# Gate and up matrices of a mixture of experts by one Winograd-Strassen level: seven quarter products for eight

### What does this kernel compute?

```
x = x + tanh(g_xattn) * cross_attention(layernorm(x), ctx)      # x: (8, 256, 512), float32
n = layernorm(x)                                                # 2,048 tokens of 512
weights = golden_weights(n @ Wr / temperature)                  # one weight per token and expert
gate = einsum('btd,edf->betf', n, Wg)                           # 8 experts, 512 x 512 each
up   = einsum('btd,edf->betf', n, Wu)
h    = silu(gate) * up
e_out = einsum('betf,efd->betd', h, Wd)
x = x + tanh(g_ffn) * einsum('bte,betd->btd', weights, e_out)
```

### What does the change do?

A step is now 1,024 tokens of one expert (16 steps). Gate, then up, is the product of a 2 by 2 matrix of token quarters (512 tokens by 256 inputs) with a 2 by 2 matrix of weight quarters, computed by seven products of quarters. Four sums of quarters of the tokens (S1 to S4) are formed once, in the attention's turns; four of each gate and up matrix (T1 to T4) by GpSimd for each expert, and all are split into high and low f16 parts. Each product fills two PSUM banks, and VectorE reads both in one instruction to form the result quarters (u2, u4, c22, c12, c21). GpSimd now makes the low parts of the weights and of h. The scale of h is taken from the scales of the weights, without finding its maximum. One f32 buffer of one matrix (`raw`) takes all weight loads in turn; gate and up rotate over three f16 slots, down has one. The sequence loops of all engines are unrolled, and the tiles of the first step that ran between the last turns of the attention are gone, but for the first product of gate. The edits inside the attention's turns are left out below.

```diff
+        def parts(m):
+            return (m + 1) // 3 * 7 + (0, 3, 6)[(m + 1) % 3]
+        def combos(m):
+            return ((m + 1) // 3 * 2 + (m + 1) % 3) * 4
+        def wslot(e, w):
+            return (2 * e + w) % 3
+        def slot_phase(g):
+            return 4 * (g // 2) + 2 + g % 2
...
+                sp.dma_start(acc[:, b * CT:(b + 1) * CT, :], x_v[b]).then_inc(x_loaded, 16)
 
             def load_in2(b):
-                wait_apart(sp, theta_mm, b)
-                wait_apart(sp, res_ready, b * CT)
...
+            def weight_sums(m):
+                before = combos(m - 1)
+                b11, b12 = raw[:, 0:2, 0:HF], raw[:, 0:2, HF:F]
+                b21, b22 = raw[:, 2:4, 0:HF], raw[:, 2:4, HF:F]
+                t1, t3, t2, t4 = (tw[:, i] for i in range(4))
+                pool.wait_ge(raw_scaled, m + 1)
+                if m:
+                    pool.wait_ge(w_high, parts(m - 1))
+                    pool.wait_ge(w_low, parts(m - 1))
+                nc.gpsimd.tensor_tensor(t1, b12, b11, ALU.subtract).then_inc(tw_done, 1)
+                nc.gpsimd.tensor_tensor(t3, b22, b12, ALU.subtract).then_inc(tw_done, 1)
+                pool.wait_ge(tw_done, before + 1)
+                nc.gpsimd.tensor_tensor(t2, b22, t1, ALU.subtract).then_inc(tw_done, 1)
+                pool.wait_ge(tw_done, before + 3)
+                nc.gpsimd.tensor_tensor(t4, b21, t2, ALU.subtract).then_inc(tw_done, 1)
+            def weight_low(m):
+                e, w = m // 3, m % 3
+                before = parts(m - 1)
+                if w == 2:
+                    pool.wait_ge(w_high, before + 1)
+                    nc.gpsimd.tensor_tensor(wdl[:], raw[:], wdh[:], ALU.subtract).then_inc(w_low, 1)
+                    return
+                h, l = woh[wslot(e, w)], wol[wslot(e, w)]
+                pool.wait_ge(w_high, before + 1)
+                nc.gpsimd.tensor_tensor(l[:, 0:2].rearrange("p o k n -> p (o k) n"), raw[:, :, 0:HF],
+                                        h[:, 0:2].rearrange("p o k n -> p (o k) n"), ALU.subtract).then_inc(w_low, 1)
+                pool.wait_ge(w_high, before + 2)
+                nc.gpsimd.tensor_tensor(l[:, 2], raw[:, 2:4, HF:F], h[:, 2], ALU.subtract).then_inc(w_low, 1)
+                pool.wait_ge(w_high, before + 3)
+                nc.gpsimd.tensor_tensor(l[:, 3:7].rearrange("p o k n -> p (o k n)"),
+                                        tw[:].rearrange("p o k n -> p (o k n)"),
+                                        h[:, 3:7].rearrange("p o k n -> p (o k n)"), ALU.subtract).then_inc(w_low, 1)
...
+            def hidden_low(s, k):
+                i, j = QUARTERS[k]
+                of = gt[:, gate_bufs(s)[3]] if k == 0 else ut[:, (2, 1, 0)[k - 1]]
+                pool.wait_ge(hh_ready, 4 * s + k + 1)
+                nc.gpsimd.tensor_tensor(quarter(hl, i, j), of, quarter(hh, i, j), ALU.subtract).then_inc(hl_ready, 1)
...
+            for s in range(STEPS):
+                e, odd = s // 2, s % 2
+                if s == 0:
+                    more_sums(NB - 1)
+                    weight_reduced(2)
+                    weight_low(2)
+                for k in range(2, 4):
+                    if s:
+                        hidden_low(s - 1, k)
+                if e + 1 < E and odd:
+                    weight_reduced(3 * e + 3)
+                    weight_sums(3 * e + 3)
+                    weight_low(3 * e + 3)
+                if e and not odd:
+                    weight_reduced(3 * e + 1)
+                    weight_sums(3 * e + 1)
+                    weight_low(3 * e + 1)
+                    weight_reduced(3 * e + 2)
+                    weight_low(3 * e + 2)
+                for k in range(2):
+                    hidden_low(s, k)
+            for k in range(2, 4):
+                hidden_low(STEPS - 1, k)
 
         def proj_w(which, k):
...
+            def weight_scaled(m):
+                par, w = m // 3 % 2, m % 3
+                act.wait_ge(w_scaled, m + 1)
+                nc.scalar.activation(raw[:], raw[:], ACT.Copy, scale=scale[:, par, w:w + 1]).then_inc(raw_scaled, 1)
+            def weight_high(m):
+                e, w = m // 3, m % 3
+                act.wait_ge(raw_scaled, m + 1)
+                if w == 2:
+                    if e:
+                        act.wait_ge(down_mm, 2 * e * TPS)
+                    nc.scalar.copy(wdh[:], raw[:]).then_inc(w_high, 1)
+                    return
+                h, g = woh[wslot(e, w)], 2 * e + w
+                if g >= 3:
+                    act.wait_ge(b_mm, 3 * (slot_phase(g - 3) + 1))
+                nc.scalar.copy(h[:, 0:2].rearrange("p o k n -> p (o k) n"), raw[:, :, 0:HF]).then_inc(w_high, 1)
+                nc.scalar.copy(h[:, 2], raw[:, 2:4, HF:F]).then_inc(w_high, 1)
+                act.wait_ge(tw_done, combos(m))
...
+            def p1_copy(n):
+                s, up = n // 2, n % 2
+                act.wait_ge(a_mm, 2 * n + 1)
+                if up:
+                    if s:
+                        act.wait_ge(hl_ready, 4 * s)
+                    act.wait_ge(w_coefs, 2 * (s // 2) + 1)
+                    nc.scalar.activation(ut[:, 0], ps_a[:], ACT.Copy, scale=up_coef[:, s // 2 % 2:s // 2 % 2 + 1]) \
+                        .then_inc(p1_copied, 1)
+                else:
+                    if s:
+                        act.wait_ge(hl_ready, 4 * s - 3)
+                    nc.scalar.copy(gt[:, gate_bufs(s)[0]], ps_a[:]).then_inc(p1_copied, 1)
+            def silu(s, k):
...
+                i, j = QUARTERS[k]
+                act.wait_ge(h_done, 4 * s + k + 1)
+                if s:
+                    act.wait_ge(down_mm, s * TPS)
+                of = gt[:, gate_bufs(s)[3]] if k == 0 else ut[:, (2, 1, 0)[k - 1]]
+                nc.scalar.copy(quarter(hh, i, j), of).then_inc(hh_ready, 1)
+            act.wait_ge(bias_loaded, 16 * BIAS_LOADS)
+            for i in range(-1, LAST_TURN + 1):
...
+            for s in range(STEPS):
+                e, odd = s // 2, s % 2
+                p1_copy(2 * s)
+                if s:
+                    hidden_high(s - 1, 3)
+                for k in range(4):
+                    silu(s, k)
+                if s == 0:
+                    sums_high(NB - 1, 0)
+                    sums_high(NB - 1, 1)
+                    act.wait_ge(route_z, 1)
+                    nc.scalar.activation(plane[:, 1], plane[:, 0], ACT.Exp, scale=-1.0).then_inc(route_exp, 1)
+                    weight_scaled(2)
+                    weight_high(2)
+                if e + 1 < E and odd:
+                    weight_scaled(3 * e + 3)
+                    weight_high(3 * e + 3)
+                if e and not odd:
+                    weight_scaled(3 * e + 1)
+                    weight_high(3 * e + 1)
+                p1_copy(2 * s + 1)
+                if s == 0:
+                    act.wait_ge(route_dist, 1)
+                    nc.scalar.activation(plane[:, 4], plane[:, 3], ACT.Exp, scale=-1.0 / 0.1).then_inc(route_exp, 1)
+                    nc.scalar.activation(plane[:, 5], plane[:, 3], ACT.Exp, scale=-1.0 / 0.3).then_inc(route_exp, 1)
+                if e and not odd:
+                    weight_scaled(3 * e + 2)
+                    weight_high(3 * e + 2)
+                for k in range(3):
+                    hidden_high(s, k)
+            hidden_high(STEPS - 1, 3)
...
+            def sum_of(n, ps, with_, to, done):
+                by = up_coef[:, n // 4 % 2:n // 4 % 2 + 1] if n % 2 else 1.0
+                nc.vector.scalar_tensor_tensor(flat(to), flat(ps[:]), by, flat(with_), ALU.mult, ALU.add).then_inc(done, 1)
+            def bufs(n):
+                if n % 2:
+                    return ut[:, 0], ut[:, 1], ut[:, 2]
+                t21, t12, t22, _ = gate_bufs(n // 2)
+                return gt[:, t21], gt[:, t12], gt[:, t22]
+            def u2(n):
+                t21, t12, t22 = bufs(n)
+                dve.wait_ge(b_mm, 3 * n + 1)
+                dve.wait_ge(p1_copied, n + 1)
+                sum_of(n, ps_b, t21, t21, u2_done)
+            def u4(n):
+                t21, t12, t22 = bufs(n)
+                dve.wait_ge(c_mm, 2 * n + 1)
+                dve.wait_ge(u2_done, n + 1)
+                if n % 2 and n > 1:
+                    dve.wait_ge(hl_ready, 4 * (n // 2) - 1)
+                sum_of(n, ps_c, t21, t12, u4_done)
+            def c22(n):
+                t21, t12, t22 = bufs(n)
+                dve.wait_ge(b_mm, 3 * n + 2)
+                dve.wait_ge(u4_done, n + 1)
+                if n % 2 and n > 1:
+                    dve.wait_ge(hl_ready, 4 * (n // 2) - 2)
+                sum_of(n, ps_b, t12, t22, c22_done)
+            def c12(n):
+                t21, t12, t22 = bufs(n)
+                dve.wait_ge(c_mm, 2 * n + 2)
+                sum_of(n, ps_c, t12, t12, c12_done)
+            def c21(n):
+                t21, t12, t22 = bufs(n)
+                dve.wait_ge(b_mm, 3 * n + 3)
```

(255 more changed lines are left out.)

706 lines of the change are left out of this document (315 added, 391 removed).

### What does the profiler show before the change?

How to read it: one execution, slowest core, us unless ns; L and a number is a source line. 1 busy time by engine, 2 the same in 40 slices (tenths; PEclk the granted TensorE clock), 3 DMA queues, 4 the chain that set the end, 5 groups by cost and what they waited for, 6 DMA issues and landing times.

```text
span 1210.0 us, 13842 instructions
## 1 busy us (share of the span) xinstructions
PE 1151.8 (95%) x5320; PEld 540.5 (45%) x5320; DVE 639.6 (53%) x1068; ACT 286.0 (24%) x349; POOL 81.2 (7%) x116
## 2 busy tenths in 40 slices
PE   4777988799999999999999999999999999999998
PEld 2444554344444444444444444444444444444443
DVE  2768986486435643465335533563366336633334
ACT  2336544313111311131112211131113111311110
POOL 0413341100000000000000000000000000000000
PEclk9897999899999999999999999999999999999999
DMA  2402100200200020002000200020002000000001
GB/s 87 174 35 70 52 1 2 105 1 1 105 1 1 1 105 2 1 1 105 1 1 1 105 1 2 1 105 1 1 1 105 1 1 1 1 1 1 36 35 70
DMA packets 22056, 39.65 MB, mean 33 GB/s; under 512 B 2672, under 2 KB 3312, under 8 KB 22000
## 3 DMA queue, kind: packets, MB, share of 16 engines
q1 hardware_dynamic: 20864, 38.29, 8.9%
q10 hardware_dynamic: 1136, 0.53, 0.2%
HBM read 34.62 MB, written 4.19 MB: 32 GB/s over the span
## 4 chain that ended last, share of the span: by engine, by line
PE 89%; issue 5%; DVE 4%; ACT 1%; POOL 1%; DMA 0%; POOLq 0%; ACTq 0%; DVEq 0%; SPq 0%
PE bank L1082 18%; PE bank L1083 18%; PE bank L1084 18%; PE bank L1102 9%; PE bank L1104 9%; PE bank L1103 9%; PE bank L995 1%; PE bank L1047 1%; PE bank L1005 1%; PE bank L958 1%; PE bank L983 1%; PE bank L962 1%; DVE wh L747 1%; PE bank L1014 0%; PE bank L1025 0%
## 5 line engine op out<-in xcount | busy, mean ns | idle before, releaser
L1082 PE MATMUL bank<-xh,wh 128*128 128x512 f16 x1024 | 389.7, 381 | 5.6 <-ACT silu L534 4.2
L1083 PE MATMUL bank<-xl,wh 128*128 128x512 f16 x1024 | 389.6, 380 | 0.0
L1084 PE MATMUL bank<-xh,wl 128*128 128x512 f16 x1024 | 389.5, 380 | 0.0
L644 DVE SCALAR_TENSOR_TENSOR hbuf<-bank,unscale,silu 128x512 f32<-128x512 f32 x128 | 96.1, 751 | 376.5 <-PE bank L1084 373.7
L534 ACT ACTIVATE silu<-bank,unscale 128x512 f32<-128x512 f32 x128 | 87.8, 687 | 613.9 <-PE bank L1084 613.8
L1102 PE MATMUL bank<-wh,hh 128*128 128x512 f16 x512 | 194.1, 379 | 0.8 <-DVE acc L900 0.8
L1103 PE MATMUL bank<-wl,hh 128*128 128x512 f16 x512 | 194.0, 379 | 0.0
L1104 PE MATMUL bank<-wh,hl 128*128 128x512 f16 x512 | 194.0, 379 | 0.0
L1082 PEld LDWEIGHTS bank<-xh,wh 128*128 128x128 f16 x1024 | 100.6, 98 | 128.8 <-ACT silu L534 4.7
L1083 PEld LDWEIGHTS bank<-xl,wh 128*128 128x128 f16 x1024 | 100.5, 98 | 121.9 <-issue 2.6
L1084 PEld LDWEIGHTS bank<-xh,wl 128*128 128x128 f16 x1024 | 100.5, 98 | 121.8 <-issue 1.6
(11 more groups left out here) (130 smaller groups left out, 647.8 us busy)
## 6 DMA issues: line engine op xcount, KB each, us to landing
wraw<-in_L_ffn_Wg_dram SPq DMA_DIRECT2D x8, 1024.0 KB, 5.3
wraw<-in_L_ffn_Wu_dram SPq DMA_DIRECT2D x8, 1024.0 KB, 7.6
wraw<-in_L_ffn_Wd_dram SPq DMA_DIRECT2D x8, 1024.0 KB, 10.4
acc<-in_x_dram SPq DMA_DIRECT2D x8, 512.0 KB, 4.6
out_dram<-acc SPq DMA_DIRECT2D x16, 256.0 KB, 2.0
wh<-in_ctx_dram SPq DMA_DIRECT2D x7, 512.0 KB, 3.5
wh<-in_ctx_dram ACTq DMA_DIRECT2D x1, 512.0 KB, 4.4
gamma<-in_L_xattn_ln_gamma_dram SPq DMA_DIRECT2D x1, 256.0 KB, 5.9
```

The costliest lines, as they stand in the source:

```text
L644: nc.vector.scalar_tensor_tensor(hbuf[:, f], ps_up[f % 2][:], unscale[:, WEIGHTS + par, 1:2], silu[:, f % 2], ALU.mult, ALU.mult).then_inc ...
L1082: nc.tensor.matmul(ps[f % 2][:], a, xh[:, k, tok], start=(k == 0), stop=False)
L1083: nc.tensor.matmul(ps[f % 2][:], a, xl[:, k, tok], start=False, stop=False)
L1084: last = nc.tensor.matmul(ps[f % 2][:], b, xh[:, k, tok], start=False, stop=(k == KD - 1))
```

### What were the times without the change?

| what | value |
|---|---|
| time, median of 3 (lowest to highest) | 1215.73 us (1213.79 to 1216.37) |
| span of the profiled execution | 1210.0 us |
| TensorE matmul busy (PE) | 1151.8 us, 95% |
| VectorE busy (DVE) | 639.6 us, 53% |
| ScalarE busy (ACT) | 286.0 us, 24% |
| GpSimd busy (POOL) | 81.2 us, 7% |
| chain that ended last | PE 89%, issue 5%, DVE 4% |

### What was expected?

The prediction took TensorE to bound the kernel where the change acts. It summed 1215.7 - 82.7 (fewer matmuls) + 98 (stalls) - 18.7 (issue gaps) to 1212 us, range 1180 to 1245 us.

### Did it help?

Slower: a run takes 10.7% more time than it did.

The changed kernel takes 1344.88 us (median of 4 runs, 1342.85 to 1347.03) against 1214.76 us before in the same session: a ratio of 1.1069, 95% interval 1.1051 to 1.1087. It is 130 us slower. The forecast was 1212 us, from 1180 to 1245.

The account below looks back on a forecast made before the run.

Parts of the forecast that it names:

- its term for the stalls of the steps: Even steps of seven experts: TensorE stalls on late weight preparation, 14 us per expert, about 98 us given back.
- its terms for everything else: Outside the stalls: 82.7 us saved by fewer matmuls, 18.7 us by issue gaps leaving, nothing for tiles no longer hidden.
- 384 matmuls fewer are worth 82.7 us: Expert steps: gate and up fall from 3,072 to 2,688 matmuls at 0.2155 us each, saving 82.7 us.
- Two stalls of some 4 and 10 us per expert, 98 us in all: Even step: TensorE waits some 4 us for up's preparation, some 10 us behind down's; seven experts lose about 98 us.
- two terms that it had estimated without a row: Down's preparation in the even step: making its scale, 1 us, and copying the next gate's first product, 1.2 us.
- Ahead of the steps, 18.7 us should leave with the loops, and nothing is to be counted for the attention: Before the steps: three issue gaps leave with the loops, 18.7 us; tiles no longer hidden in attention turns count nothing.
- its strongest risk: GpSimd's added work, tokens and sums, delays its small attention steps and lengthens turns; both stalls run a third longer: about 1245 us.
- the tiles that are no longer hidden: Tiles formerly between the attention's last turns: no longer hidden, but they also lengthened those turns, so nothing counted.
- The three issue gaps of 6.08, 6.92 and 5.67 us come from the loops: Ahead of the steps: these three gaps should leave when the loops are unrolled, saving 18.7 us.
- Moving up's maximum alone would return 47 us, down's alone 78 us: Follow-up theories, experts 1 to 7: earlier maxima give about 1298 and 1267 us from 1345; rival 1335 to 1350 us.

### Why was the prediction wrong?

The main cause of the slowdown is where the preparation of the weights stands in the engines' programs. Moving four VectorE calls per expert, with all work and all seven products kept, took the changed kernel from 1344.9 to 1244.9 us: 100 of the 130 us hang on place, not on the amount of work. Leaving the first expert's gate and up preparation out of the attention's turns, alone, took it to 1296.6 us; that run takes work away, so for this part place and amount are not told apart. Both together gave 1202.1 us, 12 us less than the kernel before, ratio 0.9899 (0.9883 to 0.9916). These 12 us do not yet prove the saving, because the kernel before prepares its first expert in the turns too, and by the trace one of its turns takes 32.9 us with it where the next ones take 17.5 to 18.4 us. That fewer matmuls save time is shown by the steps with the four calls moved and all work kept: an expert took 119.6 us for 528 matmuls, where the 576 of before take 124.1 us.

The sum of the forecast was 1212 us and the kernel took 1344.9 us. About 40 of the 133 us between lie in its term for the stalls of the steps (98 us, measured 138), and about 95 in its terms for everything else (18.7 us less, measured 76 us more).

Point by point:

- *384 matmuls fewer are worth 82.7 us.* Right as a count and a rate: away from stalls they follow each other at 0.2155 us as before.
- *Two stalls of some 4 and 10 us per expert, 98 us in all.* The mechanism was right: preparation in a fixed order ends after TensorE wants it. The trace has 33.2 us of waits for the low parts of up and 56.9 us for the copy of gate's first product, 90 us, and each vanished when its maximum was taken earlier. Of two terms that it had estimated without a row, the copy took 1.0 us for 1.2; the making of down's scale took 3.3 us for 1, from the end of its maximum to the start of its scaling. The 98 us were still too small: an expert took 133.5 us for 113.8 us of matmuls, so the steps lose 138 us. Missing were the two waits for the sum c21, VectorE's last result quarter of a matrix, 1 us each per expert and 14 us in all, and the clock. Behind both long stalls matmuls run at half rate for a while. The rows on the clock after such a stall and after a short one, in the changed kernel:

```profile
587.88:592.00 4.12, 4.12 (x10) 1.45 (x11) 2.45 (x2) 0.89 (x1) 4.12 (x3) 0.50 0.26 98
...
642.88:646.00 3.12, 3.12 (x15) 1.47 (x16) 3.08 (x2) 0.73 (x1) 2.03 (x1) 1.00 0.02 5
```

  The first window follows a wait of 8.05 us: granted clock 0.50, the 1.2 GHz level, one matmul per 0.43 us. The second follows a wait of 1.02 us: granted clock 1.00, the 2.4 GHz level. Some eight to eleven matmuls per long stall run at the lower level, some 2 us each time (9 x 0.215), about 27 us for the fourteen stalls by this estimate, so a stall costs more than it lasts. With the maximum of up alone moved, 50 us came back for 33.2 us of waits.
- *Ahead of the steps, 18.7 us should leave with the loops, and nothing is to be counted for the attention.* This is the step that failed most. The gaps did not leave with the loops, as the point on them below shows, and the attention, the first expert and the end became 76 us longer. The forecast had put the new preparation in the attention at nothing. With the first expert's gate and up preparation left out the kernel took 48 us less. ScalarE had waited 9.39 and 10.81 us in its queue for GpSimd's sums, and the load of the next context block had stood behind a load that waits for GpSimd, which cost TensorE 8.02 us. Two turns of 39.6 and 30.3 us became 17.5 and 22.4 us, with the sums of the tokens in place. A third fell from 29.4 to 17.1 us; that one took 32.9 us in the kernel before as well, so by these turns some 12 of the 48 us are not owed to the change, and some 36 are. The forecast named slower turns only as its strongest risk, with the tokens' sums as one cause.
- *The rest of the 76 us, some 40 us,* was not taken apart by runs. The trace shows only where the 76 us lie. Everything up to the start of the unbroken steps, in the kernel before and in the changed one:

```profile
0.00:239.69 239.69, 185.56 (x857) 103.23 (x857) 160.44 (x339) 99.83 (x175) 67.32 (x78) 0.93 0.19 66
```

```profile
0.00:255.63 255.63, 169.94 (x708) 96.90 (x709) 158.37 (x307) 102.29 (x181) 114.58 (x111) 0.85 0.15 50
```

  Of the 857 matmuls of the kernel before 144 belong to the steps, the tiles between the last turns, 31.0 us at 0.2155 us each; of the 708 of the changed kernel only 12 do, 2.6 us. The changed kernel starts its steps 16 us later and with 28 us more of them to do, 44 us in all, most of the 36 us above among them; the other 32 us lie in the first expert and at the end. There TensorE waits 12.8 us for the copy of up's first product behind the scaling of the first down matrix, 5.2 us for a c21, and 10.1 us at the end, where the last down follows up directly and waits for the last low part of h. The forecast also counted nothing for the tiles that are no longer hidden; no run puts them back, so what they cost stays open.
- *The three issue gaps of 6.08, 6.92 and 5.67 us come from the loops.* A misreading. They stand around GpSimd's maximum across partitions, in the kernel before as in the unrolled one (the third ends at 235.73 us with such a maximum). GpSimd's own timeline, idle time before in brackets, first of the kernel before, then of the changed one:

```profile
81.36 0.40 POOL L421 PARTITION_ALL_REDUCE am_all<-am  x1 [7.96 <-issue]
88.75 0.59 POOL L379 TENSOR_TENSOR rstdh<-veh,neg_half 128x1 f32<-128x1 f32 x1 [7.00 <-issue]
```

```profile
159.10 0.41 POOL L375 PARTITION_ALL_REDUCE am_all<-am  x1 [5.80 <-issue]
166.19 0.59 POOL L452 TENSOR_TENSOR rstdh<-veh,neg_half 128x1 f32<-128x1 f32 x1 [6.68 <-issue]
```

  In the changed kernel an instruction of 0.41 us takes 12.9 us of the queue with its two gaps. The Trainium skill, GPSIMD Engine Reference, section 2.1 Instruction dispatch, says that the first call to a freshly loaded kernel pays an instruction load of about 6 us that no row shows. The gaps agree with that, if both changes of kind pay it; no run here takes the two apart.
- *Moving up's maximum alone would return 47 us, down's alone 78 us,* it was expected once the stalls were known: 50 and 50 were measured. With down's maximum moved, TensorE waited 2.6 us for the sum c21 instead of 0.9 us in that step, because the product of silu(gate) and up took 4.61 us instead of 1.23 us beside a GpSimd instruction. The wait of 2.59 us was mostly followed by half clock as well, so part of the gain was spent.

### What carries over to other kernels?

When TensorE is the bound and its work is cut, write down for each helper engine at what point of its program the next preparation starts, and not only how busy it is: here the helpers were busy for only 29% to 49%, and the kernel became 130 us slower. A call that starts a chain across several engines (maximum, scale, sums, split) belongs at the first gap after its data has landed; four moved calls were worth 100 us. Count a stall of TensorE of some microseconds at its length plus the slow matmuls behind it. And before a run that leaves work out is compared with the kernel before, ask what that kernel pays for the same work.

### What did the runs show of the hardware?

- VectorE's product of two f32 tiles in SBUF, 128x1024, took 1.23 us with GpSimd idle and 1.74 to 4.61 us beside a GpSimd instruction on SBUF, the longer the more of that instruction was left: it ended 1.08 us after it each time, so it waited for its end. The sums with one operand in PSUM kept to 1.2 to 1.3 us. Writing the product as scalar_tensor_tensor changed nothing (1245.77 us for 1244.88 us). The Trainium skill, SBUF — State Buffer, section Who interferes with whom, says that a VectorE instruction with two SBUF inputs contends with a GpSimd instruction that reads SBUF, that the shared pair of ports is an exclusive lock, and that the order of issue decides who blocks. The durations here agree with that.
- A wait of TensorE of about 1 us left the granted clock at 1.00. With both maxima moved, a wait of 2.59 us comes once in each of seven experts; six times it was followed by 0.50 a little later, and by matmuls at 0.43 us. The first time it was not; the windows behind that one and behind a later one:

```profile
433.24:436.24 3.00, 3.00 (x14) 1.39 (x15) 1.97 (x2) 1.79 (x2) 3.00 (x2) 1.00 0.00 0
...
671.30:674.30 3.00, 3.00 (x9) 1.08 (x8) 1.26 (x1) 1.23 (x2) 3.00 (x2) 0.50 0.00 0
```
